# Side work of a selective scan moved to other states: a Mamba, feed-forward and attention kernel

## The edit

PSUM banks of the feed-forward stages are exchanged. In `BESIDE`, convolutions of batch 1 stand in other states, the last chunk's b3_rest, b3_mid and b3_low leave it for the feed-forward stage, du of chunk 2 enters it, z and `half_norm` of the first half stand earlier. The projection and its addition, the silu of z, `half_normalise`, `add_out`, `first_drive`, `half_turn(2)`, the parts of `qkv` and du of chunk 3 are issued at other places, and waits for `out_read` stand later or become waits for `q_ready`.

```diff
-UP, SUM = (2, 1, 4), (0, 3)
+UP, SUM = (2, 1, 0), (3, 4)
 BESIDE = [
...
-    [("softplus", 1), ("norm", 1, 5), ("b3_rest", 1), ("turn", 3)],
-    [("du", 1), ("b3_mid", 1), ("turned", 3), ("x", 2, 0, 0)],
-    [("b3_low", 1), ("x", 2, 0, 1)],
-    [("x_out", 2, 0), ("x", 2, 1, 0)],
+    [("softplus", 1), ("norm", 1, 5), ("b3_rest", 1), ("turn", 3), ("x", 2, 0, 0)],
+    [("du", 1), ("b3_mid", 1), ("turned", 3), ("x", 2, 0, 1)],
+    [("b3_low", 1), ("x_out", 2, 0), ("x", 2, 1, 0)],
     [("x", 2, 1, 1)],
     [("x_out", 2, 1), ("x", 3, 0, 0)],
     [("x", 3, 0, 1)],
-    [("x_out", 3, 0), ("x", 3, 1, 0)],
-    [],
+    [("x_out", 3, 0)],
+    [("x", 3, 1, 0)],
     [("x", 3, 1, 1)],
     [("x_out", 3, 1), ("silu", 2), ("x1", 1)],
...
-    [("b3_high", 3), ("b3_low", 2)],
-    [("b3_rest", 3), ("z", 2, 0), ("z", 2, 1)],
-    outs("z", 2) + [("z", 3, 0)],
-    [("b3_mid", 3), ("z", 3, 1), ("half_turn", 0)],
-    outs("z", 3) + [("half_turned", 0), ("b3_low", 3)],
+    [("b3_low", 2)],
+    [("z", 2, 0), ("z", 2, 1), ("b3_high", 3)],
+    outs("z", 2) + [("z", 3, 0), ("du", 2)],
+    [("z", 3, 1), ("half_turn", 0)],
+    outs("z", 3) + [("half_turned", 0)],
+    [],
     [],
 ]
-KEY = (3, 7, 10, 14, 17, 21, 24, 27)
-PROJECT = 21
+KEY = (4, 7, 10, 14, 17, 21, 24, 27)
+PROJECT = 20
+Y_OF_U = ((2, 3), (2, 3), (6, 9), (3, 7))
-    BESIDE[25].append(("half_norm", 0, _p))
+    BESIDE[22].append(("half_norm", 0, _p))
 # gpsimd
+                elif name == "du" and k >= NCH:
+                    delta_u(k)
...
+            add_b2(0)
             root(ROOTS_FIRST + 1)
-            add_b2(0)
-            delta_u(NCH)
             add_b2(1)
-            delta_u(NCH + 1)
             normalise(2)
             normalise(3)
             for m in range(2 * NST):
                 products(NCH + m // NST, m % NST // NPT, m % NPT)
+                if m == 5:
+                    delta_u(NCH + 1)
 # scalar; the late units are the same in the vector engine's ffn
-                late = (2, 4) if groups[0] < 6 else ()
+                late = {0: (1, 4), 2: (4,), 6: ()}[groups[0]]
...
-                    if q and n == 6:
+                    if q and n == 4:
                         mamba_out(q - 1)
             def aside(n):
-                if n == 4:
+                if n == 2:
+                    step("b3_mid", 2 * NCH - 1)
+                elif n == 3:
                     s.activation(zs[:, 1, :, :], zs[:, 1, :, :], ACT.Silu).then_inc(z_ready, 1)
+                elif n == 4:
                     half_turned(1)
             ffn((0, 1), aside)
             exp_tables()
-            act.wait_ge(out_read, 2)
+            act.wait_ge(q_ready, 2 * FC)
 # vector
+                lag = {0: 2, 2: 4, 6: 4}[groups[0]]
-                    if n >= 4 and units[n - 4] % FC == FC - 1:
-                        add_out(units[n - 4] // FC)
+                    if n >= lag and units[n - lag] % FC == FC - 1:
+                        add_out(units[n - lag] // FC)
-                    if q and n == 9:
+                    if q and n == 6:
                         add_mamba(q - 1)
             def aside(n, j):
-                if (n, j) == (1, 1):
+                if (n, j) == (0, 3):
+                    step("b3_rest", 2 * NCH - 1)
+                elif (n, j) == (1, 1):
                     gate(NCH - 1)
                 elif (n, j) == (2, 1):
                     add_mamba(NCH - 1)
                     half_norm(1)
-                elif (n, j) == (3, 3):
+                elif (n, j) == (3, 1):
                     half_normalise(1)
-                elif (n, j) == (10, 0):
+                elif (n, j) == (5, 3):
+                    step("b3_low", 2 * NCH - 1)
+                elif (n, j) == (6, 0):
                     half_norm(2)
+                elif (n, j) == (9, 0):
+                    first_drive(NCH)
             ffn((0, 1), aside)
             half_norm(3)
-            first_drive(NCH)
 # tensor
+                up(units[2], units[0])
                 for n in range(len(units) + 2):
-                    aside(n)
-                    if n == 0 and gated:
-                        pe.wait_ge(y2_ready, gated)
-                        aside("gated")
-                    split = groups[0] < 6 and n in (2, 3)
-                    if n + 2 < len(units) and not split:
+                    aside(n, 0)
+                    if n >= 1 and n + 2 < len(units) and n not in split:
                         up(units[n + 2], units[0])
+                    aside(n, 1)
                     if n >= 1 and n - 1 < len(units):
                         down(units[n - 1])
-                    if split and n == 3:
-                        half_turn(1 if groups[0] == 0 else 5)
-                        up(units[4], units[0])
-                        up(units[5], units[0])
+                    aside(n, 2)
...
-                    if q and n == 5:
+                    if q and n == 3:
                         project_y(q - 1)
...
-            def aside(n):
-                if n == 0:
+            def aside(n, j):
+                if (n, j) == (0, 0):
                     y_sum(NCH - 1, NST // NPT - 1, NPT - 1)
-                elif n == "gated":
+                elif (n, j) == (1, 1):
                     project_y(NCH - 1)
-            ffn((0, 1), aside, EH * NCH)
-            pe.wait_ge(q_ready, 2 * FC)
-            pe.wait_ge(out_read, 2)
+                elif (n, j) == (3, 0):
+                    half_turn(1)
+                    up(4, 0)
+                    up(5, 0)
+                elif (n, j) == (8, 0):
+                    pe.wait_ge(q_ready, 2 * FC - 1)
+                    pe.wait_ge(b3_ready, NCH + 1)
+                    b_row(NCH, 0, 0)
+            ffn((0, 1), aside, EH * NCH, (2, 3))
+            half_turn(2)
             for m in range(2 * NST):
...
+                if m == 1:
+                    pe.wait_ge(out_read, 2)
                 scan_state(q, n // NPT, n % NPT)
                 if m == 0:
-                    half_turn(2)
                     qkv(0, 0)
                 elif m == 1:
                     half_turn(3)
                 elif m == 2:
-                    qkv(0, 1)
+                    qkv(0, 1, v=False)
+                elif m == 3:
+                    qkv(0, 1, q=False, k=False)
```

More of the change, by code:

```diff
@@ L139 @@
     sum((side_use(s) for s in TURN_FIRST + ALONE), [])
-    + sum((side_use(s) for n in range(NST + 6) for s in BESIDE[n]), []) + [("out", 0, 1)]
-    + sum((side_use(s) for n in range(NST + 6, 2 * NST) for s in BESIDE[n]), []) + [("out", 1, 1)]
+    + sum((side_use(s) for n in range(NST + 4) for s in BESIDE[n]), []) + [("out", 0, 1)]
+    + sum((side_use(s) for n in range(NST + 4, 2 * NST) for s in BESIDE[n]), []) + [("out", 1, 1)]
     + [("half", 1, 1), ("half", 2, 1), ("qkv", (0, 0), 3), ("half", 3, 1), ("qkv", (0, 1), 3), ("out", 2, 1),
@@ L766, in _ @@
                     qkv_copies(0, 0)
-                elif m == 2:
                     half_turned(3)
@@ L1035, in ffn @@
                 n_units = len(units)
-                late = (2, 4) if groups[0] < 6 else ()
-                for n in range(n_units + 4):
+                late = {0: (1, 4), 2: (4,), 6: ()}[groups[0]]
+                lag = {0: 2, 2: 4, 6: 4}[groups[0]]
+                for n in range(n_units + lag):
                     aside(n, 0)
@@ L1313, in scan_state @@
                 if state_n == 0 and q % NCH == 0:
-                    pe.wait_ge(b3_ready, q + 1)
-                    b_row(q, 0, 0)
+                    if q == 0:
+                        pe.wait_ge(b3_ready, 1)
+                        b_row(q, 0, 0)
                     b_row(q, 0, 1)
@@ L1325, in scan_state @@
                     pe.wait_ge(y2_ready, EH * q)
-                if state_n in (2, 3):
-                    y_of_u(q, state_n - 2)
+                if state_n in Y_OF_U[q]:
+                    y_of_u(q, Y_OF_U[q].index(state_n))
                 if state_n != 0:
@@ L1351, in up, with ffn @@
                 mm(ps[:, UP[(U - first) % 3], :], w1_v[:, U % FC, :], xT_of(b)[:, cols(h)], start=True, stop=True).then_inc(hid_in_psum, 1)
-            def ffn(groups, aside, gated=0):
+            def ffn(groups, aside, gated=0, split=()):
                 units = [FC * g_ + f for g_ in groups for f in range(FC)]
@@ L1359, in down @@
                     pe.wait_ge(act_ready, U + 1)
+                    if U == units[0] and gated:
+                        pe.wait_ge(y2_ready, gated)
                     if f == 0 and g_ >= 2:
@@ L1369, in ffn, with qkv @@
                 up(units[1], units[0])
+                up(units[2], units[0])
                 for n in range(len(units) + 2):
-                    aside(n)
-                    if n == 0 and gated:
-                        pe.wait_ge(y2_ready, gated)
-                        aside("gated")
-                    split = groups[0] < 6 and n in (2, 3)
-                    if n + 2 < len(units) and not split:
+                    aside(n, 0)
```

(44 more changed lines are left out.)

## What the kernel has to compute

```python
x = x + mamba(layernorm(x))            # (2, 1024, 128), E=256 channels, 16 states
x = x + ffn(layernorm(x))              # 512 hidden, sin() inside, relu
x = x + attention(layernorm(x))        # softmax over the queries
x = x + ffn(layernorm(x))

def mamba(x):
    x_in, z = split(rmsnorm(x, w) @ W_in)
    u = silu(causal_conv(x_in, 4 taps))
    dt, B, C = split(u @ W_x)
    delta = softplus(dt @ W_dt + b_dt)
    h[t] = exp(delta[t] * A) * h[t-1] + (delta[t] * u[t]) * B[t]   # per channel and state
    y[t] = sum over states of h[t] * C[t]
    return residual + ((y + u * D) * silu(z)) @ W_out

def ffn(x):
    h = x @ W1 + b1
    h = h + 0.1 * phase * w_imag * sin(theta + 0.1 * h)
    return relu(h) @ W2 + b2
```

## Baseline

| | |
|---|---|
| time, median of 3 | 475.15 us (474.95 to 475.79) |
| the profiled execution | 473.61 us, its span 471.8 us |
| TensorE busy | 378.1 us (80%) |
| VectorE busy | 379.5 us (80%) |
| ScalarE busy | 254.9 us (54%) |
| GpSimd busy | 258.3 us (55%) |
| batch 0's scan, first product to last scan instruction | 42.34 to 171.4 us |
| first feed-forward stage, to the first scan instruction of batch 1 | 171.4 to 209.62 us |

### Its profile

One profiled execution on the slowest core, in us unless ns is written; L12 is line 12 of the kernel. 1 busy time (PEld: TensorE's weight loads), 2 busy tenths in 40 slices (PEclk: granted clock), 3 DMA queues, 4 the chain that ended last, 5 costly groups with the idle time before them and its releaser, 6 DMA issues. The chain is left out here.

```text
span 471.8 us, 4867 instructions
## 1 busy us (share of the span) xinstructions
PE 378.1 (80%) x1392; PEld 215.9 (46%) x1392; DVE 379.5 (80%) x645; ACT 254.9 (54%) x443; POOL 258.3 (55%) x259
## 2 busy tenths in 40 slices
PE   1959987979595985749989959998968887799785
PEld 1324343423251435425445425653636665577564
DVE  5989989979778989597899997999964983456465
ACT  2266697533557565635655633554565774344563
POOL 4828848856568665266577954778653605000430
PEclk9979989998898799777999998998998998999987
DMA  6235424330023151001122250000000000000001
GB/s 186 63 116 157 136 75 153 134 133 1 0 94 134 44 142 44 0 1 47 44 89 77 76 117 1 1 1 0 1 1 0 24 0 23 1 1 1 0 1 45
DMA packets 18027, 25.54 MB, mean 54 GB/s; under 512 B 2192, under 2 KB 7120, under 8 KB 18000
## 3 DMA queue, kind: packets, MB, share of 16 engines
q1 hardware_dynamic: 18000, 25.23, 17.1%
HBM read 23.92 MB, written 1.31 MB: 53 GB/s over the span
## 5 line engine op out<-in xcount | busy, mean ns | idle before, releaser
L504 POOL TENSOR_TENSOR prod<-hs,c_all 128x512 f32<-128x512 f32 x128 | 164.1, 1304 | 88.1 <-DVE hs L960 64.6
L1302 PE MATMUL ps<-prod,ident 128*128 128x512 f32 x256 | 130.9, 635 | 6.7 <-DVE y L979 6.2
L660 ACT ACTIVATE ps<-delta,a_sb 128x512 f32<-128x512 f32 x128 | 87.8, 691 | 73.5 <-DVE hs L960 70.6
L960 DVE TENSOR_TENSOR_SCAN hs<-ps,state,dbu 128x512 f32<-128x512 f32 x64 | 78.3, 1264 | 4.6 <-issue 3.0
L943 DVE TENSOR_TENSOR dbu<-ps,du 128x512 f32<-128x512 f32 x112 | 72.1, 678 | 10.6 <-PE ps L1296 10.3
L960 DVE TENSOR_TENSOR_SCAN hs<-ps,dbu 128x512 f32<-128x512 f32 x64 | 74.4, 1203 | 3.3 <-issue 2.6
L1302 PEld LDWEIGHTS ps<-prod,ident 128*128 128x128 f32 x256 | 50.7, 201 | 55.5 <-issue 37.9
L455 POOL TENSOR_TENSOR rstd<-var_eps,minus_half 128x4 f32<-128x4 f32 (+1 forms) x15 | 16.6, 1104 | 99.1 <-DVE var_eps L825 94.5
L1296 PE MATMUL ps<-b,bsel 96*128 96x512 bf16 x64 | 26.5, 414 | 37.4 <-DVE dbu L943 34.5
L1363 PE MATMUL ps<-w_sb,u 128*128 128x128 f32 x256 | 39.4, 303 | 15.3 <-DVE u L1023 15.2
L1363 PEld LDWEIGHTS ps<-w_sb,u 128*128 128x128 f32 x256 | 35.6, 211 | 26.5 <-DVE u L1023 21.9
(11 more groups left out here) (123 smaller groups left out, 515.7 us busy)
## 6 DMA issues: line engine op xcount, KB each, us to landing
c_all<-bc_scratch SPq DMA_DIRECT2D x32, 512.0 KB, 3.7
b_rows<-bc_scratch SPq DMA_DIRECT2D x4, 1024.0 KB, 8.3
out_dram<-x_tok SPq DMA_DIRECT2D x4, 256.0 KB, 2.3
x_tok<-ttn_a_hidden_states_dram SPq DMA_DIRECT2D x2, 256.0 KB, 3.1
hs<-in_L_attn_a_conv_w_dram SPq DMA_DIRECT2D x1, 512.0 KB, 4.7
x_tok<-ttn_a_hidden_states_dram SPq DMA_DIRECT2D x1, 512.0 KB, 3.9
w_sb<-in_L_ffn_W_dram SPq DMA_DIRECT2D x2, 256.0 KB, 3.8
win_sb<-in_L_attn_a_W_in_dram SPq DMA_DIRECT2D x1, 256.0 KB, 3.7
```

The lines of the kernel that those rows point to most:

```text
L504: g.tensor_tensor(prod[:, sl, :], hs[:, sl, :], c_row, ALU.mult).then_inc(prod_ready, 1)
L660: s.activation(ps[:, DA + h, :], delta[:, b, h, c * CH:(c + 1) * CH], ACT.Exp, scale=a_sb[:, h, bass.ds(i * NPT + r, 1)]).then_inc(dA_read ...
L960: v_.tensor_tensor_scan(hs[:, sl, :], ps[:, DA + h, :], dbu[:, sl, :], initial, ALU.mult, ALU.add)\
L1302: mm(ps[:, YY + h, :], ident[:, :], prod[:, (2 * r + h) % SLOTS, :], start=is0(i) and r == 0, stop=True, skip_group_check=True).then_inc(y ...
```

## Forecast, written ahead of the run

VectorE was taken to set the pace in the scans, a chain through four engines in the feed-forward stage between. Terms 2 + 2.2 + 0.5 + 4 + 2 - 1 = 9.7 us faster: 475.15 to about 465.5 us, range 460 to 471.

## Measured

The kernel now needs 1.6% less time.

The kernel after takes 467.52 us (median of 4, 466.67 to 469.92), the one before, timed beside it, 475.05 us: a ratio of 0.984 (0.981 to 0.988), 7.5 us faster. The profiled executions differ by 6.7 us. The page of after begins so; the busy times are almost those of before, so the gain is waiting that went away.

What follows compares the result with a forecast made beforehand.

Steps and rivals of the forecast that it cites:

- the feed-forward stretch: Between the two scans: half norm two places earlier, silu one unit earlier, du taken out; about 4 us gained.
- the convolutions: Convolutions starting a state earlier may give 0.5 us.
- Taking GpSimd's two du out of the stage: Feed-forward stage: the 2.79 us du, beside which VectorE's relu ran slowly, leaves; part of the about 4 us.
- Writing the half norm earlier: Feed-forward stage: the half norm, written late ahead of a 4.55 us VectorE wait, moves two places earlier; part of about 4 us.
- The silu of z: Feed-forward stage: the 1.89 us silu directly ahead of the transposed copy runs one unit earlier; part of about 4 us.
- Projection two states earlier: Batch 0's scan: issued beside a stall from the silu of u, the 2.30 us TensorE wait at 132.56 mostly goes; 2 us.
- The last b3_rest and b3_low: 0.79 and 1.43 us of VectorE work move from the scan into the feed-forward stage, where VectorE idles; 2.2 us gained.
- The handover: Next scan starts on the last unit's reads; half of the 2.42 us wait at 217.79 and some handover go; 2 us.
- Both du in scan states: On GpSimd inside scan states, whose products VectorE awaits two states later; 1 us lost.

## Afterwards

### Why the prediction was right in the time and wrong in half of its sum

Forecast were 465.5 us (460 to 471), worked out as 9.7 us of gain; measured are 467.52 us against 475.05, 7.5 us, and 6.8 us between the two profiles. The time lay in the range, but only two terms of the sum held (the feed-forward stretch and the convolutions); what three others lacked was partly made up by 2.15 us at the end of the kernel that no term stands for. Without that piece the profiles would be 4.7 us apart, so that the time came so near to the forecast is in part luck.

**The main cause is the feed-forward stretch between the two scans, as forecast: from the first product of y with silu(z) to the first scan of batch 1 it takes 31.01 us in place of 34.88, -3.87 of -6.84 us; forecast were 4 us.** The size repeats: the kernel before gave 34.88 us, and 34.77 with its order alone changed; three kernels with the new arrangement gave 31.01, 31.17 and, with the b3 steps taken out of the stage again, 30.71. The path was named rightly: half norm (the layer norm of 512 tokens), its transposition by TensorE, ScalarE's copy of that, then the next four units; up to that copy the change gains 4.61 us, and 0.74 is given back behind it. The parts are not equal:

- Taking GpSimd's two du out of the stage, which the prediction named, is the largest: alone, on the kernel before, it shortens the stretch by 2.62 us. Beside GpSimd's multiplication VectorE runs slowly there: before, relu took 2.57 us at 183.90, and 0.47 us with both du moved out; with the half norm written earlier but du left in place, the normalisation took 3.63 us against 1.11. Not all of the slowness is du's: the sum of the phase term at 182.69, 1.29 us against 0.69, stood beside GpSimd's addition of b2 (182.17 us, 1.26 us long), and with both du gone it still takes 1.29 us. The Trainium skill, page "SBUF — State Buffer", section "Who interferes with whom", says that VectorE and GpSimd share one pair of ports as an exclusive lock, that a VectorE instruction with two SBUF inputs contends for it with a GpSimd instruction that reads SBUF, and that with VectorE in a two-port mode, which a tensor_scalar can enter, the one that issues first holds the pair for its whole instruction. This case's trace agrees: the relu that took 2.57 us ended at 186.47 us, 0.29 us behind the du beside it (183.39 to 186.18 us). The relu in the timeline of VectorE, before and with only the two du moved:

```profile
183.90 2.57 DVE L1023 TENSOR_SCALAR u<-u,b_sb 128x512 f32<-128x512 f32 x1
```

```profile
183.25 0.47 DVE L1025 TENSOR_SCALAR u<-u,b_sb 128x512 f32<-128x512 f32 x1
```

- Writing the half norm earlier and turning it ahead of the down product gained 0.11 us alone, because the normalisation ran into that du.
- The silu of z was not last before, as the prediction had it: the copy waited 2.94 us for TensorE after it had ended. It becomes last when the half norm is early: with the silu alone put back into its old place in the kernel after, the stretch is 33.16 us in place of 31.01.
- The silu can stand early only because the third and fourth up products (TensorE's first product of a unit) are issued ahead. With du, order and silu but the old up products it delayed a delta that VectorE waited 2.20 us for (stretch 31.97 us); with them the stretch was 30.96 us. The prediction did not mention these products.

**Projection two states earlier, forecast 2 us: wrong.** The 2.30 us wait at 132.56 us went, as said, but a new one of 3.57 us stands ahead of the scan at 147.00, where the same place waited 1.19 us. In the kernel before, the half norm of the first half and its addition (144.57 to 147.64 us) filled the time in which ScalarE loads tables, computes softplus and loads tables again (141.05 to 147.32 us) and makes no decay for a further scan. The change moved them to a state where VectorE had work anyway. With only these two back beside the softplus block, the wait became 1.26 us, and the stretch from state 19 (of the 32 of batch 0's two chunks) to state 25, whose scan had waited, took 25.08 us in place of 29.05; 0.59 of these 3.97 us goes with TensorE's clock. The kernel took 463.58 us, 3.9 us less than the kernel after; that the two figures agree is chance, since the total also holds 1.7 us less ahead of these states, 2.3 us less in batch 1's scan and 5.3 us more behind it, where the code is the same. The failed step was to price an ended wait without asking what the moved work had covered in its old place. The timeline of VectorE in the kernel before shows the cover:

```profile
144.57 0.80 DVE L991 TENSOR_TENSOR x_tok<-y,x_tok 128x512 f32<-128x512 f32 x1
145.40 0.87 DVE L840 BATCH_NORM_STATS2 stats<-x_tok 128x6 f32<-128x128 f32 x4
...
149.51 2.46 DVE L960 TENSOR_TENSOR_SCAN hs<-ps,state,dbu 128x512 f32<-128x512 f32 x2 [1.19 <-ACT ps L660]
```

**The last b3_rest and b3_low (two of the steps that split a chunk's B into three bfloat16 parts) out of the scan, forecast 2.2 us: wrong.** From state 16 to its end VectorE's scan is only 1.08 us shorter (70.47 in place of 71.55), and from there to the first product of y with silu(z) 1.34 us longer (4.58 in place of 3.24). GpSimd's last products, now with du ahead of them in its queue, end at 172.56 in place of 173.34 us, and b_rest itself takes 1.76 us beside them in its new place. With the three steps alone put back in the kernel after, state 25 to batch 1's first scan took 58.67 in place of 58.45 us: the move is worth 0.2 us. The step that failed was to count VectorE's time as the run's time at the end of a chunk, where the sums of GpSimd's last products end last. That these two terms gave nothing repeats: from state 16 to the first product of y with silu(z) the five kernels with the projection and these steps in their old places took 74.57 to 76.51 us, the kernel after and the one with the late silu 75.05 and 76.50 us, and the one with the half norm back beside softplus 68.88 us.

**Convolutions a state earlier, forecast 0.5 us: held, with more gained than forecast.** The wait of 2.31 us ahead of the product at 98.74 became two of 0.56 and 0.59 us. Up to state 16 the kernel after is 0.70 us shorter, but its profile is the longest of the four with the new order, 66.81 to 67.98 us (median 67.00); the five with the old one took 68.33 to 70.24 us (median 68.76).

**The handover, forecast 2 us: hardly there.** The 2.42 us wait at 217.79 was to be halved; 2.26 us at 214.05, for ScalarE, stand in its place, and batch 1's scan is 0.38 us shorter, which is within what it moves by with TensorE's clock (last part). Nor did starting that scan on the last reads help: a kernel with du, order, silu and up products alone, with the handover as before and the b3 steps still in the scan, has a stretch of 30.96 us, and the kernel after with the b3 steps put back 30.71 us, so the handover is worth about 0.25 us there. From the fifth unit's phase sum to the first scan VectorE takes 16.67 us after (188.78 to 205.45) and 15.93 before (193.69 to 209.62), and is idle for 1.9 and 2.0 us of it. VectorE's own work fills nearly all of that stretch, and b3_low (0.68 us) has been added to it; a reordering can win no more than the idle time.

**Both du in scan states, forecast -1 us: not seen as a stall of its own in the kernel after, but the danger was real and larger.** With only the two du moved, batch 1's scan took 131.52 us in place of 129.10, so that the kernel gained nothing (474.61 us, ratio 0.995 to 1.002) though its feed-forward stretch was 2.62 us shorter; two further kernels with du there and the other places as before show the loss too (131.45 and 132.23 us). In the kernel after the scan takes 128.72 us. That the later first key tile or the other places of y make the difference is the likeliest reading; it was not tried alone.

**What the sum had not.** From the last pair of scans to the end the kernel after is 2.15 us shorter, and no term stands for it. Four kernels with the new code there spread by 5.9 us with TensorE's clock (shown in the last part), 130.38 to 136.32 us, on either side of the 133.08 us of the kernel before, so this piece is not put down to the change or to chance; that stays open.

### What to carry to other kernels

Before side work is moved, look at what it covers in its old place: work that fills the time of another engine's block (here tables and softplus) is free or nearly free there, and cost 3.4 us of the scan in its new place. When a chain through four engines is to be shortened, take away the slow-down that several of its links share first (here GpSimd's multiplications beside VectorE), and expect the reorderings to pay only together: each alone moved the wait to the next link. Read a part's worth from the stretch between two landmarks around it, since the total also moves with stretches that the edit doesn't touch, and read TensorE's granted clock in that stretch beside it.

### What the runs showed of the hardware

The end of the kernel, from the last pair of scans, took 130.93, 130.38, 136.26 and 136.32 us in four kernels that run the same code there: after, after with the late silu, with the half norm moved back, and with b3 moved back. TensorE's granted clock goes with it: over the whole of that end it is 0.95, 0.95, 0.89 and 0.89. Batch 1's scan, the same code in these four as well, took 128.72, 130.03, 126.43 and 126.42 us at 0.93, 0.92, 0.97 and 0.97. The stretches of TensorE at the start of that end, for the kernel after, then for the one with the half norm moved back; the columns are the stretch, its length, TensorE's busy time and instructions, the granted clock, DMA share and GB/s:

```profile
344.00:348.00 4.00, 2.19 (x13) 0.85 0.00 0
348.00:352.00 4.00, 3.23 (x18) 0.72 0.00 0
```

```profile
334.00:338.00 4.00, 1.46 (x9) 0.91 0.00 0
338.00:342.00 4.00, 3.66 (x15) 0.50 0.00 0
342.00:346.00 4.00, 3.23 (x10) 0.50 0.00 0
```

In the second kernel the clock stays at the lower level, 1.2 GHz, for 8 us after a stretch in which TensorE was busy 1.46 of 4 us; in the first it is mixed after one with 2.19 of 4. The same four up products, from the timeline of TensorE in the kernel after and in the other:

```profile
351.95 2.08 PE L1363 MATMUL ps<-xnT,w_sb 128*128 128x512 f32 x4 [0.77 <-ACT xnT L585]
```

```profile
344.08 3.67 PE L1363 MATMUL ps<-xnT,w_sb 128*128 128x512 f32 x4 [0.77 <-ACT xnT L585]
```

On that path 1.6 us are lost in one group. These are profiled executions, one of each kernel, so how often the clock falls there is not known. In the kernel before the whole time goes with it too: of 19 executions the shortest took 471.70 us at a mean granted clock of 0.94 and the longest 478.36 us at 0.92; the four of the kernel after, all at 0.93, do not show it. So differences of 2 to 3 us between totals, of the kind that most of these edits make, cannot be read without the stretch that they come from.
